# A graph layer's score pass: when a group's sums and half one-hot are made, and how the item keys are loaded

### What does this kernel compute?

```python
fh = (h @ W_head.T).reshape(n, H, HD)
ft = (h @ W_tail.T).reshape(n, H, HD)
fe = (h @ W_ent.T).reshape(n, H, HD)
e = jax.nn.leaky_relu(fh[src] * ft[dst], SLOPE)
e = jnp.einsum('ehd,xhd->eh', e, attn)
e = e * log_in[dst][:, None] / HD
emax = jax.ops.segment_max(e, dst, num_segments=n)
ex = jnp.exp(e - emax[dst])
esum = jax.ops.segment_sum(ex, dst, num_segments=n)
a = ex / esum[dst]
```

### What does the change do?

In the score pass the second gather of a group, not the third, now has the semaphore of its own. VectorE waits for it, makes the sums of the group before, then the half one-hot, and only then waits for the last gather and the tails; before, the sums came behind the first product. In the later passes the names of two waits change places. The 16 chunks of the keys are loaded one per two groups over eight iterations, where four chunks stood at the head of each of four iterations. VectorE's work on the keys moves from iterations 38, 40 and 41 to 43, 45 and 48.

```diff
-        KEY_LOAD_AT, KEY_AT, KEY_AT2 = 33, 38, 40
-        KEY_PER_ITER = CHUNKS // 4
+        KEY_LOAD_AT, KEY_AT, KEY_AT2, ENDS_AT = 33, 43, 45, 48
+        KEY_PER_ITER = 2
+        KEY_LOADS = CHUNKS // KEY_PER_ITER
...
                     for k in range(SLOTS):
-                        sp.wait_ge(got_first[k], first_at(0, r))
+                        sp.wait_ge(got_second[k], second_at(0, r))
                         sp.wait_ge(got[k], got_at(0, r, k, r0))
...
-                            landed = ((got, got, got_first, got) if table is tab_he else
+                            landed = ((got, got_second, got, got) if table is tab_he else
                                       (got_first, got_second, got, got))[j]
...
-            def score_groups(r0, r1):
+            def score_groups(r0, r1, first_key=None):
                 with act.Fori(r0, r1) as r:
                     for k in range(SLOTS):
+                        if first_key is not None and k % 2 == 0:
+                            load_key(first_key + k // 2)
                         act.wait_ge(hot_turned, r * SLOTS + (k + 1))
...
+            def load_key(c):
+                own = item_key_d[c].rearrange("r e -> (r e)")
+                act.dma_start(key[c * HEADS:(c + 1) * HEADS, :],
+                              own[0:KEY_MAIN].partition_broadcast(HEADS)).then_inc(key_in, 16)
+                act.dma_start(key_last[c * HEADS:(c + 1) * HEADS, :],
+                              own[KEY_MAIN:L].partition_broadcast(HEADS)).then_inc(key_in, 16)
+
+            for r0, r1 in cut(WIN_TURN_AT, *range(KEY_LOAD_AT, KEY_LOAD_AT + KEY_LOADS + 1), ITERS):
                 if r0 == KEY_LOAD_AT:
                     act.wait_ge(key_out, 16 * (P // CHUNKS))
                     act.wait_ge(win_out, 64)
-                if KEY_LOAD_AT <= r0 < KEY_LOAD_AT + 4:
-                    for c in range((r0 - KEY_LOAD_AT) * KEY_PER_ITER, (r0 - KEY_LOAD_AT + 1) * KEY_PER_ITER):
-                        own = item_key_d[c].rearrange("r e -> (r e)")
-                        act.dma_start(key[c * HEADS:(c + 1) * HEADS, :],
-                                      own[0:KEY_MAIN].partition_broadcast(HEADS)).then_inc(key_in, 16)
-                        act.dma_start(key_last[c * HEADS:(c + 1) * HEADS, :],
-                                      own[KEY_MAIN:L].partition_broadcast(HEADS)).then_inc(key_in, 16)
-                score_groups(r0, r1)
+                keyed = KEY_LOAD_AT <= r0 < KEY_LOAD_AT + KEY_LOADS
+                score_groups(r0, r1, (r0 - KEY_LOAD_AT) * KEY_PER_ITER if keyed else None)
...
             def score_groups(r0, r1):
                 with dve.Fori(r0, r1) as r:
                     for k in range(SLOTS):
-                        dve.wait_ge(got_first[k], first_at(0, r))
+                        heads = ga_wide[:, k, :, 0:F]
+                        dve.wait_ge(got_second[k], second_at(0, r))
+                        if k or r0:
+                            reduce_scores(r, k - 1)
                         make_picks(r, k // 2, k % 2)
-                        heads = ga_wide[:, k, :, 0:F]
                         dve.wait_ge(got[k], got_at(0, r, k, r0))
                         dve.wait_ge(tails_ready, r * SLOTS + (k + 1))
                         v.tensor_tensor(heads, heads, bank(2 + k % 2).rearrange("p (g f) -> p g f", g=G),
                                         ALU.mult).then_inc(step_link, 1)
-                        if k or r0:
-                            reduce_scores(r, k - 1)
...
-            score_groups(WIN_ROWS_AT, KEY_AT)
+            score_groups(WIN_ROWS_AT, FULL_ITERS)
+            score_groups(FULL_ITERS, KEY_AT)
...
-            score_groups(KEY_AT2, FULL_ITERS)
+            score_groups(KEY_AT2, ENDS_AT)
             link(v.tensor_reduce(ends[:, 1:2], gap[:, 0:L], AX.X, ALU.min))
...
-            score_groups(FULL_ITERS, ITERS)
+            score_groups(ENDS_AT, ITERS)
```

More of the change, by code:

```diff
@@ L468, in got_at, with second_at @@
             return r * (16 * (each - 1)) + 16 * (FULL_ITERS + each - 1)
-        def first_at(s, r):
+        def second_at(s, r):
             return r * 16 + 16 * (ITERS * s + 1)
@@ L930, in _ @@
                                ).then_inc(win_cols, 1)
-            for r0, r1 in cut(WIN_TURN_AT, *range(KEY_LOAD_AT, KEY_LOAD_AT + 5), ITERS):
+            def load_key(c):
[5 more added lines that the diff above has]
+            for r0, r1 in cut(WIN_TURN_AT, *range(KEY_LOAD_AT, KEY_LOAD_AT + KEY_LOADS + 1), ITERS):
                 if r0 == KEY_LOAD_AT:
@@ L1382, in message_groups @@
                     for k in range(SLOTS):
-                        dve.wait_ge(got_first[k], first_at(s, r))
-                        dve.wait_ge(got_second[k], led_at(s, r))
+                        dve.wait_ge(got_first[k], led_at(s, r))
+                        dve.wait_ge(got_second[k], second_at(s, r))
                         if k < SLOTS - 1:
```

### Where does the old version spend its time?

One profiled execution on the slowest core, in us unless ns is written; L12 is line 12 of the kernel. 1 busy time (PEld: TensorE's weight loads), 2 busy tenths in 40 slices (PEclk: granted clock), 3 DMA queues, 4 the chain that ended last, 5 costly groups with the idle time before them and its releaser, 6 DMA issues.

```text
span 6173.2 us, 163757 instructions
## 1 busy us (share of the span) xinstructions
PE 4620.3 (75%) x50468; PEld 4311.6 (70%) x50469; DVE 3235.4 (52%) x7318; ACT 2461.0 (40%) x6978; POOL 3685.3 (60%) x3707
## 2 busy tenths in 40 slices
PE   3654554451677999998888887888887888885999
PEld 1444453451567999997778777777777878774999
DVE  7765664768886544433555533555534555534111
ACT  0344443451003444454554454545544454542000
POOL 1477775770104777776777776777776777771000
PEclk9655555555899999998999998999999999997999
DMA  2466768770465555554555554555554555553676
GB/s 70 140 202 207 221 208 205 207 229 22 141 181 160 169 168 165 167 163 148 175 177 172 178 165 152 175 175 177 173 161 158 177 176 174 177 157 102 256 271 227
DMA packets 604035, 1069.18 MB, mean 173 GB/s; under 512 B 119907, under 2 KB 428588, under 8 KB 593485
## 3 DMA queue, kind: packets, MB, share of 16 engines
q1 hardware_dynamic: 402952, 424.56, 21.1%
q0 software_dynamic: 131232, 296.59, 17.2%
q10 hardware_dynamic: 69796, 347.36, 16.8%
HBM read 824.70 MB, written 244.61 MB: 173 GB/s over the span
## 4 chain that ended last, share of the span: by engine, by line
PE 36%; issue 18%; DVE 14%; DMA 12%; POOL 12%; ACT 5%; DVEq 2%; ACTq 2%; POOLq 0%; SPq 0%; PEldq 0%; PEld 0%
PE ps L1035 17%; POOL U L751 12%; PE ps L1283 7%; DMA U<-tab_f,stage 5%; DVE gap L1356 5%; PE ps L1069 5%; ACT U L822 3%; DMA U<-tab_he,stage 2%; DMA U<-edge_fe 2%; PE ps L1055 2%; DMA edge_fe<-U 2%; PE ps L1171 1%; DVE U L1371 1%; DVE U L1751 1%; DVE U L1723 1%
## 5 line engine op out<-in xcount | busy, mean ns | idle before, releaser
L751 POOL DMA_INDIRECT U<-tab_f,stage x2856 | 2760.8, 967 | 1223.2 <-issue 828.8
L1069 PE MATMUL ps<-U 128*125 128x128 f32 x8160 | 1285.8, 290 | 251.0 <-DVE U L1371 246.7
L1035 PE MATMUL ps<-U,picks 125*128 125x128 bf16 x19584 | 1201.5, 223 | 327.1 <-DVE gap L1356 278.6
L1371 DVE TENSOR_TENSOR U<-U,ex_it 128x512 f32<-128x512 f32 x1020 | 713.3, 699 | 1388.6 <-DMA U<-tab_f,stage 1128.3
L1035 PEld LDWEIGHTS ps<-U,picks 125*128 125x128 bf16 x19584 | 1135.8, 100 | 398.4 <-issue 264.2
L822 ACT ACTIVATE U<-iota_p,dloc 128x125 f32<-128x125 f32 x4084 | 1294.8, 389 | 95.7 <-issue 95.7
L1069 PEld LDWEIGHTS ps<-U 128*125 128x125 f32 x8160 | 1042.0, 191 | 320.7 <-issue 320.2
L751 POOL DMA_INDIRECT U<-tab_he,stage x806 | 870.9, 1080 | 451.1 <-issue 228.2
L1171 PE MATMUL ps<-U 125*128 x1632 | 421.5, 440 | 568.3 <-ACT U L916 568.3
L1171 PEld LDWEIGHTS ps<-U 125*128 125x128 f32 x1632 | 362.5, 327 | 627.7 <-issue 627.7
L1356 DVE SCALAR_TENSOR_TENSOR gap<-gap,U,ps 128x125 f32<-128x125 f32 x1408 | 487.3, 346 | 500.4 <-PE ps L1055 342.6
(11 more groups left out here) (263 smaller groups left out, 3456.9 us busy)
## 6 DMA issues: line engine op xcount, KB each, us to landing
picks<-picks_d ACTq DMA_DIRECT2D x408, 800.0 KB
adj<-gap SPq DMA_DIRECT2D x1408, 64.0 KB
picks_d<-picks SPq DMA_DIRECT2D x102, 800.0 KB, 4.6
edge_fe<-U SPq DMA_DIRECT2D x204, 256.0 KB, 2.7
U<-edge_fe SPq DMA_DIRECT2D x204, 256.0 KB, 2.9
ex_it<-adj SPq DMA_DIRECT2D x30, 1600.0 KB, 6.2
U<-adj SPq DMA_DIRECT2D x30, 1600.0 KB, 6.1
U<-tab_f,stage POOLq DMA_INDIRECT x2856
```

What stands on the lines that cost most here:

```text
L751: pool.indirect_dma_start(to[:, k, j, :], None, table, bass.IndirectOffsetOnAxis(ap=stage[:, k, j:j + 1], axis=0)).then_inc(landed[k], 16)
L1035: mm = nc.tensor.matmul(bank(7, F), picks[0:BN, t, b, :], split_of(b, b + 1)[0:BN, 0, n, :], start=(b == 0 and n == 0), stop=(b == NB - 1 ...
L1069: mm = nc.tensor.matmul(ps[0:BN, bass.ds(b * F, F)], hot[:, k, j, :], ga[:, k, j, :], start=False, stop=False, skip_group_check=True)
L1371: v.tensor_tensor(rows_, rows_, by, ALU.mult).then_inc(msgs_ready, 1)
```

### What were the times without the change?

| what | before |
|---|---|
| time, median of 3 runs (range) | 6188.26 us (6177.95 to 6192.14) |
| profiled execution, its own time | 6174.98 us |
| profiled execution, its span | 6173.2 us |
| GpSimd's gathers of the score pass (L751, from tab_he) | 806, mean 1080 ns, from 146.6 to 1394.8 us |
| VectorE's last product by the attention vector (L1647) | 1402.0 us |
| PE, VectorE, ScalarE, GpSimd busy over the span | 75%, 52%, 40%, 60% |

### What was predicted before the run?

The prediction took GpSimd's gathers to bound the score pass. Spread key loads, 32 us, and slots back sooner, 6 us, together took 38 us off 6188.26, giving 6150 us, range 6128 to 6176.

### What happened to the run time?

Run time went down by 1.7%.

The changed kernel takes 6081.91 us (median of 4 runs, 6074.73 to 6085.63) against 6186.94 us of the kernel before (4 runs): a ratio of 0.9826, with a 95% interval of 0.981 to 0.9843. That is 105 us less, where 38 were forecast. The profiled span went from 6173.2 to 6079.2 us, 94.0 us less; the profiled execution of the kernel before was one of its faster ones (6174.98 us), and the trace cannot tell where the others spent the rest.

The account below looks back on a forecast made before the run.

Parts of the forecast that it names:

- GpSimd sets the pace of the score pass: Score pass, first gathers until the scans: GpSimd is the slowest, an undisturbed 100 us holding 72 gathers.
- its waits for a staged slot: GpSimd in the score pass: 79.9 us in 59 waits can go; 224.8 us idle at its own issue stays.
- A gather takes 1.39 us with its issue: Score pass: the undisturbed pace of GpSimd, 72 gathers in 100 us, used to turn missing gathers into time.
- the shorter chain through VectorE: Score pass, VectorE and PE: worth nothing by itself while GpSimd is slower than it.
- The bursts of key loads: Score pass, 950 to 1120 us: four ScalarE bursts delay staging; 40 us can be had, 32 us counted as saved.
- Slots come back sooner: Score pass, VectorE's window work between groups: a slot returns about 2.5 us sooner, once per block, 6 us in all.
- The strongest way to the other side: Key loads: sixteen delays up to 3 us, 48 us, replace four costing 37; about 6200 us; slower given 0.06.

### Why was the prediction wrong?

The forecast was 6150 us (6128 to 6176), 38 us less than before, all of it from shorter waits of GpSimd. Measured were 6081.9 us. The waits fell about as forecast; the forecast had nothing for the gathers themselves, and they are the larger part.

**GpSimd sets the pace of the score pass, and its waits for a staged slot (a buffer slot whose indices ScalarE has copied) can be had.** Right, with one slip in the reading. The difference of the two profiled spans, 94 us, lies before the last of the pass's gathers, which starts 97.7 us sooner, and GpSimd's idle time before the gathers fell by 43.7 us (451.1 to 407.4). The slip: of the 79.9 us in 59 waits that were counted as what can go, 49 waits were plain steps of 0.30 us, as between any two gathers; only ten, 65 us in all, were longer.

**A gather takes 1.39 us with its issue whatever the change does, so the shorter chain through VectorE is worth nothing by itself.** This step failed, and it is the main cause of the outcome. Of a gather's mean 1080 ns, 0.957 us are its own; the rest is time in which VectorE holds it. A gather that begins while VectorE runs one of two instructions with both inputs in SBUF, the half one-hot (`make_picks`) or the rectifier (the instruction between the two products), waits until that instruction is over and ends some 0.83 us later. In the kernel before, the half one-hot and the rectifier cost the gathers 51.5 and 37.9 us so, in the changed kernel 16.3 and 19.3 us, and the gathers' busy time fell from 870.9 to 817.2 us: 53.7 us that the forecast put at zero. With the new order of VectorE alone, the keys loaded as before, the kernel took 6124.4 us against 6192.8 for the kernel before, run beside it, and the mean gather was 1014 ns; with the new key loading alone it took 6162.6 us and the mean gather was 1100 ns. With the rectifier's second input taken from PSUM in the kernel before, no gather was held by it and the kernel took 6152.1 us.

What in the order does it is seen in the timeline. Gathers follow each other in steps of 1.26 us. Before, at 106 of 196 groups the half one-hot began within 0.8 us of the rectifier's end, mostly 0.64 us; then the gather after one that the rectifier held began under the half one-hot, 60 times after 113 held ones, and in 57 of these it was held again. With the sums of the heads (`reduce_scores`) between the two, the half one-hot begins 1.5 us after the rectifier; the gather after a held one goes ahead of it and the next comes just as it is over, so that after 77 gathers held by the rectifier none met the half one-hot. This pair alone is 60 of the 98 fewer gathers that meet the half one-hot (157 to 59). Why the rectifier's own share fell from 37.9 to 19.3 us is not shown. The earlier landing (VectorE waiting for a group's second gather and not its third) is not needed: with the sums and the half one-hot put back behind the third landing, in the new order, the kernel took 6092.6 us and the mean gather was 1017 ns.

**The bursts of key loads cost about 40 us, of which the spread loading saves 32.** Right. GpSimd's waits after the four bursts were 39.4 us, and in the changed kernel no wait among the key loads is longer than the plain step. With the new key loading alone, the waits among the key loads came to 3.6 us and the kernel took 6162.6 us, 30 us less, though its gathers were held more often (15.6 us more busy time); together with the new order this loss is not seen.

**Slots come back sooner at the blocks of VectorE's other work, worth 6 us.** About right: the waits longer than a plain step there fell from 24.8 to 20.2 us, and with the new order alone to 22.0 us (10.17, 3.96 and 7.82).

**The strongest way to the other side, sixteen small delays, 48 us, in place of four long ones.** The delays are there, and of that size: staging waits 51.9 us for late stores among the key loads, where it was 48.0 us. They do not reach GpSimd, since each is at most 5.18 us and the slots staged ahead cover it.

The sum by the traces: 53.7 us of shorter gathers and 43.7 us of idle time, 97.4 us; the forecast had 38 us of waits alone.

### What carries over to other kernels?

Where GpSimd's indirect gathers set the pace, compare their mean with their minimum: here 1080 against 951 ns over 806 gathers was room that no wait in the profile showed. It can pay to put VectorE's instructions with two SBUF inputs where a gather does not begin under them, by their order or by an input in PSUM, before looking for shorter chains; moving one instruction shifts the others, so the holds have to be counted again. Large loads that delay another queue's small stores can be cut into pieces: here staging was delayed as long in all (51.9 us against 48.0), but in pieces of at most 5.18 us that the slots staged ahead covered.

### What did the runs show of the hardware?

- A gather on GpSimd that begins under the half one-hot or the rectifier of VectorE, each with two inputs in SBUF, ends about 0.83 us after that instruction (0.83 us at 1209.01 and 1210.60 in the kernel before, 0.83 us at 1181.47 with the rectifier's input in PSUM); unheld it takes 0.96 us. One instruction with a single input (`TENSOR_SCALAR`, 128x6530 bf16) held a gather too, which ended 0.82 us after it. A hold shows as a longer gather and not as idle time, so no wait in the profile names VectorE.
- Taking one of the rectifier's two inputs from PSUM removes the hold at the same duration of the instruction, 0.68 us in both: 138 gathers that met it lost 0.2 us in all, where 145 had lost 37.9 us.
- Holds shift each other. With the rectifier's 37.9 us gone from the kernel before, those of the half one-hot grew by 11.3 us; with the sums and the half one-hot of the changed kernel behind the third landing instead of the second, they grew by 8.8 us and the rectifier's fell by 6.1.
